# Gated cross-attention and expert layer on one core: the stacks of q and k stored in their final row order, and loaded 48 partitions at a time

## The chip, the cores and the metric

The kernel runs on one core of a Trainium2 chip. The metric is device microseconds for one execution. The kernel before took 2048.59 us (median of 3 runs, 2046.27 to 2051.76).

## What is computed

A batch of 64 sequences of 128 tokens with 256 features goes through a gated cross-attention with 16 heads of 16 features, and then through a gated layer of 8 experts, in which each expert takes its 32 best tokens of a sequence. Cut to what matters here:

```python
    x = x + jnp.tanh(g_xattn[0]) * _L0_xattn_ref(_layernorm(x, axis=-1), ctx_1024, mask_BxSxS2_ff1, ...)
    x = x + jnp.tanh(g_ffn[0]) * _L0_ffn_ref(_layernorm(x, axis=-1), ...)

    def _L0_xattn_ref(x, y, mask, Wq, bq, Wk, bk, Wv, bv, Wo, bo):
        q = x @ Wq.T + bq
        k = y @ Wk.T + bk
        v = y @ Wv.T + bv
        score = jnp.einsum('bqhd,bkhd->bhqk', q, k) / np.sqrt(HEAD)
        score = score + (1.0 - mask[:, None, :, :]) * -1000000000.0
        attn = jax.nn.softmax(score, axis=-1)
        out = jnp.einsum('bhqk,bkhd->bqhd', attn, v).reshape(B, Sq, D)
        return out @ Wo.T + bo
```

## The kernel before, in words

The program has three parts, one after the other: constants, `attention` and `moe` (the experts). Tiles of attention are named a_..., those of the experts e_..., in the profile. The change lies in attention alone.

Attention works on G = 16 groups of GB = 4 batches, T = 512 tokens. A group takes a round, and a round has U = 16 slots; a slot computes the scores of one batch and four heads. The order is written out by hand: `slots` calls each engine's `step(r, s, n)` for every round r and slot s, and each engine does in a slot what is due there. In slot s, TensorE computes the scores of the next slot (`scores`, L392), transposes the probabilities of two slots ago (L405), multiplies those of five slots ago with v (L413), and does one job of the table JOBS (L230): it transposes the normalised x, projects k (slots 2 and 3), q (4 and 5) and v, transposes and projects the output of an earlier group, and computes the gate's logits. VectorE masks the scores and takes their maximum (L564), ScalarE does the exponentials, GpSimd the normalisations and the parts of v.

A score is wanted with more precision than one pass over 16 features gives. q and k are split into a high part (written by ScalarE, L522 and L527) and a low part (by VectorE, L623 and L627), in kx and qx, two parts beside each other. For the scores the parts are stacked in the contraction: for each head of a pair (e = 0, 1), 48 partitions hold three times 16 features, from partition 64 e on, in qs as high, low, high, in kb as high, high, low (the table STACK, L227); kb is block-diagonal in e, so that one matmul does both heads of a pair. The stack has two halves, of two batches each, in buffers of their own (`qs[half]`, `kb[half]`).

Partitions change places on this way, so q and k go through scratch tensors in HBM. All DMAs are issued by SyncE (SP), in order, in its `step`:

- slots 4 and 5: a store of the k tile's chunk i (L311) once VectorE has split it; slots 6 and 7: the same for q. One store takes both parts of 128 partitions, 2 x 512 numbers each.
- slot 9: `spread_half(r, 0)` (L272): waits until all four stores of this round have landed, and then issues twelve loads, for each e and each of the three parts one of q and one of k, 16 partitions each.
- slot 12: x2 stored (L316); slot 14: xln stored (L319), after GpSimd has normalised it.
- slot 0 of the next round: x and ctx of the group after (L290, L293), then `spread_half(r - 1, 1)`, the other twelve loads. Slots 1 and 3: the mask (L299) and x again for the residual (L303).

TensorE waits for half 0 ahead of the scores of a group's first slot (which it computes in slot 15), and for half 1 eight slots later (L396). The rows of q and k in the scratch are those of the projection, head after head; the load picks out the heads with the right e:

```python
    heads_v = {"q": q_dram.rearrange("g x c (j e d) t -> g x e d (c j) t", e=2, d=DH), ...
    for e in range(2):
        for n in range(3):
            rows = slice(e * 64 + n * DH, e * 64 + (n + 1) * DH)
            sp.dma_start(raw(qs[half][rows]).rearrange("d c j t -> d (c j) t"), heads_v["q"][g % 2, STACK["q"][n], e][:, :, t])
```

Of the kernel before, what the change touches and what calls it, by code (L numbers as in the profile page):

```python
# [19 lines left out]
F32 = mybir.dt.float32  # L20
# [65 lines left out]
def raw(ap):  # L86

    return ap.bitcast(F32)
# [58 lines left out]
def attention(nc, c, a, x2_dram, xln_dram, q_dram, k_dram):  # L147
# [3 lines left out]
    with ExitStack() as ctx:  # L151
# [69 lines left out]
        mask_v = a["mask"].rearrange("(g b) q k -> g q b k", b=GB)  # L221
        x2_v = x2_dram.rearrange("(g b) p d -> g p b d", b=GB)
        xln_v = xln_dram.rearrange("(g b) p d -> g p b d", b=GB)
        heads_v = {"q": q_dram.rearrange("g x c (j e d) t -> g x e d (c j) t", e=2, d=DH),
                   "k": k_dram.rearrange("g x c (j e d) t -> g x e d (c j) t", e=2, d=DH)}

        STACK = {"q": (0, 1, 0), "k": (0, 0, 1)}  # L227

# [32 lines left out]
        @block.sync  # L261
        def _(sp):
            for name in WN:
                sp.dma_start(w[name][:], a[f"w{name}T"].rearrange("(c p) n -> p c n", p=P)).then_inc(w_loaded, 16)
            sp.dma_start(gateT[:], a["gateT"].rearrange("(c p) n -> p c n", p=P)).then_inc(const_loaded, 16)
            with nc.allow_non_contiguous_dma(reason="bias columns, once"):
                sp.dma_start(bqk[:, 0, :], a["bq"].rearrange("(c p) -> p c", p=P)).then_inc(const_loaded, 16)
                sp.dma_start(bqk[:, 1, :], a["bk"].rearrange("(c p) -> p c", p=P)).then_inc(const_loaded, 16)
                sp.dma_start(bvT[:], a["bv"].rearrange("(c p) -> p c", p=P)).then_inc(const_loaded, 16)
            sp.dma_start(bo[:], a["bo"].partition_broadcast(P)).then_inc(const_loaded, 16)  # L270

            def spread_half(g, half):  # L272
                sp.wait_ge(q_stored, 32 * (g + 1))
                sp.wait_ge(k_stored, 32 * (g + 1))
                if g:
                    sp.wait_ge(score_full, (g - 1) * U + (half + 1) * U // 2)
                t = slice(half * 2 * S, (half + 1) * 2 * S)
                for e in range(2):
                    for n in range(3):
                        rows = slice(e * 64 + n * DH, e * 64 + (n + 1) * DH)  # L280
                        sp.dma_start(raw(qs[half][rows]).rearrange("d c j t -> d (c j) t"), heads_v["q"][g % 2, STACK["q"][n], e][:, :, t]).then_inc(spread[half], 16)
                        sp.dma_start(raw(kb[half][rows, :, :, e, :]).rearrange("d c j t -> d (c j) t"), heads_v["k"][g % 2, STACK["k"][n], e][:, :, t]
                                     ).then_inc(spread[half], 16)

            def step(r, s, n):
                if s == 0:
                    if 0 <= r + 1 < G:
                        if r >= 0:
                            sp.wait_ge(xn_ready, (r + 1) * GB)
                        sp.dma_start(x_in[:], x_v[r + 1]).then_inc(x_loaded, 16)  # L290
                        if r >= 1:
                            sp.wait_ge(v_full, r * 2)
                        sp.dma_start(yT[:, (r + 1) % 2], y_v[r + 1]).then_inc(y_loaded[(r + 1) % 2], 16)  # L293
                    if 0 <= r - 1 < G:
                        spread_half(r - 1, 1)
                if s == 1 and 0 <= r < G:
                    if r:
                        sp.wait_ge(far_ready, r)
                    sp.dma_start(mask[:], mask_v[r]).then_inc(mask_loaded, 16)  # L299
                if s == 3 and 0 <= r - 2 < G:  # L300
                    if r > 2:
                        sp.wait_ge(x2_ready, (r - 2) * 2)
                    sp.dma_start(x_res[:], x_v[r - 2]).then_inc(xres_loaded, 16)  # L303
                for name, at, dram, tile, split, stored in (("k", 4, k_dram, kx, k_split, k_stored), ("q", 6, q_dram, qx, q_split, q_stored)):
                    if s in (at, at + 1) and 0 <= r < G:
                        i = s - at
                        if r >= 2:
                            for half in range(2):
                                sp.wait_ge(spread[half], 16 * 12 * (r - 1))
                        sp.wait_ge(split, r * 2 + i + 1)  # L310
                        sp.dma_start(dram[r % 2, :, i].rearrange("x p t -> p x t"), raw(tile[:, i])).then_inc(stored, 16)  # L311
                if s == 9 and 0 <= r < G:
                    spread_half(r, 0)
                if s == 12 and 0 <= r - 2 < G:
                    sp.wait_ge(x2_ready, (r - 1) * 2)
                    sp.dma_start(x2_v[r - 2], x2[:]).then_inc(x2_stored, 16)  # L316
                if s == 14 and 0 <= r - 2 < G:
                    sp.wait_ge(xln_ready, (r - 1) * GB)
                    sp.dma_start(xln_v[r - 2], xln[:]).then_inc(xln_stored, 16)  # L319

            sp.wait_ge(fixed, 3)
            slots(step)
            sp.wait_ge(x2_stored, 16 * G)
            sp.wait_ge(xln_stored, 16 * G)
# [61 lines left out]
        def _(pe):  # L386
# [5 lines left out]
            def scores(u):  # L392
                g, b, m = u // U, u % U // UB, u % UB
                half, ch, t = b // 2, m // 2, slice((b % 2) * S, (b % 2 + 1) * S)
                if u % (U // 2) == 0:
                    pe.wait_ge(spread[half], 16 * 12 * (g + 1))  # L396
                if u >= 2:
                    pe.wait_ge(negs_ready, u - 1)
                for i in range(2):
                    j = (m % 2) * 2 + i  # L400
                    end = nc.tensor.matmul(score_ps[u % 2][:, 2 * i:2 * i + 2, :], qs[half][:, ch, j, t], kb[half][:, ch, j, :, t],  # L401
                                           start=True, stop=True)
                end.then_inc(score_full, 1)
# [86 lines left out]
        def _(act):  # L490
# [20 lines left out]
            def read(kind, g, i):  # L511
                ps = bank(kind, g, i)
                if kind == "xnT":
                    act.wait_ge(xnT_full, g * 2 + i + 1)
                    if g:
                        act.wait_ge(q_full, g * 2)
                    nc.scalar.activation(xnT[:, i, :], ps[:], ACT.Copy).then_inc(xnT_out, 1)
                if kind == "k":
                    act.wait_ge(k_full, g * 2 + i + 1)
                    if g:  # L520
                        act.wait_ge(k_stored, 32 * g)
                    nc.scalar.activation(kx[:, i, 0, :], ps[:], ACT.Identity, bias=bqk[:, 1, i:i + 1]).then_inc(khi_ready, 1)  # L522
                if kind == "q":
                    act.wait_ge(q_full, g * 2 + i + 1)
                    if g:
                        act.wait_ge(q_stored, 32 * g)
                    nc.scalar.activation(qx[:, i, 0, :], ps[:], ACT.Identity, bias=bqk[:, 0, i:i + 1]).then_inc(qhi_ready, 1)  # L527
                if kind == "oT":
                    act.wait_ge(oT_full, g * 2 + i + 1)
                    if g:  # L530
                        act.wait_ge(wo_full, g * 2)
                    nc.scalar.activation(oT[:, i, :], ps[:], ACT.Identity, bias=bvT[:, i:i + 1]).then_inc(oT_out, 1)
                if kind == "v":
                    act.wait_ge(v_full, g * 2 + i + 1)
                    if g:
                        act.wait_ge(v_ready, (g - 1) * 2 + i + 1)
                    nc.scalar.activation(v32[:, i].rearrange("p b d -> p (b d)"), ps[:], ACT.Copy).then_inc(v32_ready, 1)
                if kind == "xlnT":
                    act.wait_ge(xlnT_full, g * 2 + i + 1)
                    if g:  # L540
                        act.wait_ge(lg_full, g)
                    nc.scalar.activation(xlnT[:, i, :], ps[:], ACT.Copy).then_inc(xlnT_out, 1)
                if kind == "lg":
                    act.wait_ge(lgx_ready, g + 1)
                    nc.scalar.activation(lgx[:], lg[:], ACT.Exp).then_inc(lg_out, 1)
# [741 lines left out]
def program(nc, a, y_dram):  # L1287
    x2_dram = nc.dram_tensor("x2_scratch", [B, S, D], F32, kind="Internal").ap()
    xln_dram = nc.dram_tensor("xln_scratch", [B, S, D], F32, kind="Internal").ap()
    q_dram = nc.dram_tensor("q_scratch", [2, 2, DC, P, T], F32, kind="Internal").ap()  # L1290
    k_dram = nc.dram_tensor("k_scratch", [2, 2, DC, P, T], F32, kind="Internal").ap()
    rows_in = nc.dram_tensor("rows_in", [G, P, E * DC * GB * K], F32, kind="Internal").ap()
    rows_out = nc.dram_tensor("rows_out", [B, E, K, D], F32, kind="Internal").ap()
    with ExitStack() as ctx:
# [29 lines left out]
```

## Time and profile before

| | us |
|---|---|
| median of 3 runs | 2048.59 |
| lowest and highest | 2046.27, 2051.76 |
| the profiled execution's own time | 2047.52 |
| its span, first to last instruction | 2045.8 |
| TensorE busy | 1808.4 |
| VectorE busy | 1536.8 |
| ScalarE busy | 1058.7 |
| GpSimd busy | 582.9 |

The profile is of one execution. A share is taken over the whole span, but the span has two stages with different limits: attention, to about the sixteenth of the 40 slices, and the experts. Matmuls are pipelined and their ends are modelled, so a busy TensorE is not one at its peak. The granted TensorE clock (PEclk) is given in tenths of full speed; it averages 0.931 here. The DMA row gives the mean busy share of the core's 16 DMA engines.

### The profile page before, as it was taken

The numbers are of one execution on the slowest core, as the hardware profiler recorded it, in microseconds if no ns is written. First come the engines' busy times: TensorE is split into PE (matmuls) and PEld (weight loads), VectorE is DVE, ScalarE is ACT, GpSimd is POOL, SyncE is SP. The second block draws the span as 40 slices with busy tenths as digits, with TensorE's granted clock in tenths as the row PEclk, the third lists the DMA queues.
The fourth block names the chain that finished last, engine by engine and source line by source line (L and its number), as shares of the span: only waits on it lengthen the run. The fifth ranks groups of instructions, "written<-read, shape, count | busy, mean of one in ns | idle before, by whom it ended". The sixth has DMA issues, their size and how long they took to land.

```text
span 2045.8 us, 36636 instructions
## 1 busy us (share of the span) xinstructions
PE 1808.4 (88%) x11912; PEld 1552.9 (76%) x11912; DVE 1536.8 (75%) x4747; ACT 1058.7 (52%) x2212; POOL 582.9 (28%) x647
## 2 busy tenths in 40 slices
PE   2588888988888885389999999999999999999994
PEld 1477676766676674378888888888888888888884
DVE  2699888898998885467776787776888766777654
ACT  1587777777777772434443445443444433444322
POOL 5344454555444533222120211211121110111000
PEclk9788989898889986689999999999999999999996
DMA  4999999999999972435353545535465443545315
GB/s 125 157 182 180 174 203 165 177 170 174 193 175 174 194 95 92 161 131 173 118 191 104 186 164 184 193 126 173 138 234 190 156 138 118 207 140 195 96 59 180
DMA packets 230124, 326.55 MB, mean 160 GB/s; under 512 B 17840, under 2 KB 182832, under 8 KB 227888
## 3 DMA queue, kind: packets, MB, share of 16 engines
q1 hardware_dynamic: 229936, 324.22, 64.7%
q8 instruction: 97, 1.59, 0.4%
q14 instruction: 91, 0.75, 0.2%
HBM read 231.88 MB, written 92.27 MB: 158 GB/s over the span
## 4 chain that ended last, share of the span: by engine, by line
PE 56%; DMA 1%; SPq 1%; POOL 1%; DVE 1%; ACT 0%; issue 0%; DVEq 0%; ACTq 0%
PE e_y L940 6%; PE e_y L939 6%; PE e_y L938 6%; PE e_g L921 6%; PE e_g L922 6%; PE e_g L923 6%; PE e_u L921 6%; PE e_u L923 6%; PE e_u L922 6%; PE e_beside L958 2%; PE e_beside L980 2%; POOL e_xlo L1113 1%; SPq L861 0%; PE e_beside L965 0%; DMA y<-e_cy 0%
## 5 line engine op out<-in xcount | busy, mean ns | idle before, releaser
L1086 ACT ACTIVATE e_hh<-e_g 128x512 f32<-128x512 f32 x256 | 153.1, 598 | 533.7 <-PE e_g L923 533.7
L501 ACT ACTIVATE a_prob<-a_negs,a_negmax 128x128 f32<-128x128 f32 x1024 | 326.2, 391 | 135.0 <-DVE a_negmax L573 133.2
L1263 DVE TENSOR_TENSOR e_hh<-e_u,e_hh 128x512 f32<-128x512 f32 x256 | 176.8, 691 | 288.3 <-PE e_u L923 287.5
L1107 POOL TENSOR_TENSOR e_xr<-e_xf,e_xr 128x256 fp32r<-128x256 f32 x128 | 108.8, 879 | 645.3 <-ACT e_xr L1009 645.3
L939 PE MATMUL e_y<-e_wlo,e_hhi 128*128 128x256 f32 x1024 | 289.7, 283 | 0.0
L940 PE MATMUL e_y<-e_whi,e_hlo 128*128 128x256 f32 x1024 | 289.5, 283 | 0.0
L938 PE MATMUL e_y<-e_whi,e_hhi 128*128 128x256 f32 x1024 | 288.5, 282 | 0.6 <-DVE e_hlo L1269 0.6
L1177 DVE TENSOR_TENSOR e_wlo<-e_stage,e_whi 128x1024 fp32r<-128x1024 f32 x192 | 242.9, 1266 | 3.6 <-ACT e_whi L1003 3.5
L401 PE MATMUL a_score<-a_kb,a_qs 128*128 128x256 f32 x512 | 163.7, 404 | 91.2 <-DVE a_negmax L573 64.5
L573 DVE CUSTOM_DVE_ANT_0 a_negs<-a_score,a_far 128x128 f32<-128x128 f32 x1024 | 234.1, 284 | 0.6 <-issue 0.5
L1003 ACT ACTIVATE e_whi<-e_stage 128x1024 fp32r<-128x1024 f32 x192 | 202.0, 1053 | 39.1 <-DMA e_stage<-wu 39.1
L921 PE MATMUL e_g<-e_xr,e_whi 128*128 128x512 f32 x512 | 204.9, 400 | 10.9 <-POOL e_xr L1107 10.9
L582 DVE TENSOR_TENSOR a_pT<-a_pT_ps,a_pT 128x512 f16<-128x512 f32 x256 | 175.9, 687 | 42.2 <-ACT a_pT L509 42.2
L938 PEld LDWEIGHTS e_y<-e_whi,e_hhi 128*128 128x128 f32 x1024 | 195.5, 191 | 10.8 <-DVE e_hlo L1269 0.8
L401 PEld LDWEIGHTS a_score<-a_kb,a_qs 128*128 128x128 f32 x512 | 96.1, 212 | 141.3 <-DVE a_negmax L573 66.8
L939 PEld LDWEIGHTS e_y<-e_wlo,e_hhi 128*128 128x128 f32 x1024 | 195.5, 191 | 9.9
L922 PE MATMUL e_g<-e_xr,e_whi 128*128 128x512 f32 x512 | 202.1, 395 | 0.0
L923 PE MATMUL e_g<-e_xr,e_wlo 128*128 128x512 f32 x512 | 200.2, 391 | 0.0
L921 PE MATMUL e_u<-e_xr,e_whi 128*128 128x512 f32 x512 | 199.8, 390 | 0.0
L923 PE MATMUL e_u<-e_xr,e_wlo 128*128 128x512 f32 x512 | 199.7, 390 | 0.0
L922 PE MATMUL e_u<-e_xr,e_whi 128*128 128x512 f32 x512 | 199.7, 390 | 0.0
L1269 DVE TENSOR_TENSOR e_hlo<-e_hh,e_hhi 128x512 fp32r<-128x512 f32 x256 | 189.3, 739 | 8.8
(140 smaller groups left out, 3829.0 us busy)
## 6 DMA issues: line engine op xcount, KB each, us to landing
e_stage<-wg SPq DMA_DIRECT2D x64, 512.0 KB, 6.2
e_stage<-wu SPq DMA_DIRECT2D x64, 512.0 KB, 5.2
e_stage<-wd SPq DMA_DIRECT2D x64, 512.0 KB, 5.4
a_qs<-q_scratch SPq DMA_DIRECT2D x192, 128.0 KB, 8.3
a_kb<-k_scratch SPq DMA_DIRECT2D x192, 128.0 KB, 8.9
k_scratch<-a_kx SPq DMA_DIRECT2D x32, 512.0 KB, 10.3
q_scratch<-a_qx SPq DMA_DIRECT2D x32, 512.0 KB, 6.8
rows_in<-e_gx SPq DMA_DIRECT2D x16, 1024.0 KB, 3.8
```

What stands on the lines that cost most here:

```text
L401: end = nc.tensor.matmul(score_ps[u % 2][:, 2 * i:2 * i + 2, :], qs[half][:, ch, j, t], kb[half][:, ch, j, :, t], start=True, stop=True)
L501: end = nc.scalar.activation(prob[:, u % 4, h, :], negs[:, u % 2, h, :], ACT.Exp, scale=-1.0, bias=negmax[:, u % 2, h:h + 1])
L573: end = nc.vector.tensor_tensor_reduce(out=negs[:, u % 2, h, :], in0=score_ps[u % 2][:, h, :], in1=far[:, g % 2, b, :], scale=1.0, scalar= ...
L921: nc.tensor.matmul(out, w1, xr[:, q % 2, 0, ch, :], start=(ch == 0), stop=False)
L922: nc.tensor.matmul(out, w1, xr[:, q % 2, 1, ch, :], start=False, stop=False)
L923: end = nc.tensor.matmul(out, w2, xr[:, q % 2, 0, ch, :], start=False, stop=(ch == DC - 1))
L938: nc.tensor.matmul(out, hhi[:, t % 2, of], w1, start=(j == 0 and n % 2 == 0), stop=False, skip_group_check=True)
L939: nc.tensor.matmul(out, hhi[:, t % 2, of], w2, start=False, stop=False, skip_group_check=True)
L940: end = nc.tensor.matmul(out, hlo[:, t % 2, of], w1, start=False, stop=(j == FC - 1), skip_group_check=True)
L1003: nc.scalar.activation(whi[:, w % RING, k, :], stage[:, z % STAGES, :], ACT.Copy).then_inc(w_hi, 1)
L1177: nc.vector.tensor_tensor(wlo[:, w % RING, k, :], stage[:, z % STAGES, :], whi[:, w % RING, k, :], ALU.subtract).then_inc(w_lo, 1)
L1269: nc.vector.tensor_tensor(hlo[:, t % 2, :], hh[:, t % 2, :], hhi[:, t % 2, :], ALU.subtract).then_inc(h_ready, 1)
```

## The change

The scratch tensors of q and k get a new layout: for each chunk c and each e, three parts n, then 16 features d, then the four heads j of the chunk with this e, then the tokens. That is the row order of the stack. Three things follow from it.

- The columns of Wq and Wk and the entries of their biases are permuted on the host (`by_pair`), so that a chunk's 128 rows come out of the projection as e, d, j instead of j, e, d: the rows of one e are 64 partitions beside each other.
- A chunk is stored by six DMAs instead of one: for each of the three parts of the stack and each e, 64 partitions of 512 numbers, 128 KB, into one unbroken stretch of the scratch. The part that stands twice in the stack is stored twice.
- A half is loaded by eight DMAs instead of twelve: for each chunk and each e one of q and one of k, 48 partitions of 4 x 256 numbers, 192 KB.

The semaphores' counts follow (192 instead of 32 for the stores of a round, 16 x 8 instead of 16 x 12 for a half). No other engine's instructions change.

```diff
-        heads_v = {"q": q_dram.rearrange("g x c (j e d) t -> g x e d (c j) t", e=2, d=DH),
-                   "k": k_dram.rearrange("g x c (j e d) t -> g x e d (c j) t", e=2, d=DH)}
+
+        write_v = {n: dram.rearrange("g c e n d j t -> g c n e (d j) t") for n, dram in (("q", q_dram), ("k", k_dram))}
+        read_v = {n: dram.rearrange("g c e n d j t -> g c e (n d) j t") for n, dram in (("q", q_dram), ("k", k_dram))}
...
             def spread_half(g, half):
-                sp.wait_ge(q_stored, 32 * (g + 1))
-                sp.wait_ge(k_stored, 32 * (g + 1))
+                sp.wait_ge(q_stored, 192 * (g + 1))
+                sp.wait_ge(k_stored, 192 * (g + 1))
...
-                for e in range(2):
-                    for n in range(3):
-                        rows = slice(e * 64 + n * DH, e * 64 + (n + 1) * DH)
-                        sp.dma_start(raw(qs[half][rows]).rearrange("d c j t -> d (c j) t"), heads_v["q"][g % 2, STACK["q"][n], e][:, :, t]).then_inc(spread[half], 16)
-                        sp.dma_start(raw(kb[half][rows, :, :, e, :]).rearrange("d c j t -> d (c j) t"), heads_v["k"][g % 2, STACK["k"][n], e][:, :, t]
-                                     ).then_inc(spread[half], 16)
+                for ch in range(DC):
+                    for e in range(2):
+                        rows = slice(e * 64, e * 64 + 3 * DH)
+                        sp.dma_start(raw(qs[half][rows, ch]), read_v["q"][g % 2, ch, e][:, :, t]).then_inc(spread[half], 16)
+                        sp.dma_start(raw(kb[half][rows, ch, :, e, :]), read_v["k"][g % 2, ch, e][:, :, t]).then_inc(spread[half], 16)
...
                         sp.wait_ge(split, r * 2 + i + 1)
-                        sp.dma_start(dram[r % 2, :, i].rearrange("x p t -> p x t"), raw(tile[:, i])).then_inc(stored, 16)
+                        for n, x in enumerate(STACK[name]):
+                            for e in range(2):
+                                sp.dma_start(write_v[name][r % 2, i, n, e], raw(tile[e * 64:(e + 1) * 64, i, x])).then_inc(stored, 16)
...
-    q_dram = nc.dram_tensor("q_scratch", [2, 2, DC, P, T], F32, kind="Internal").ap()
-    k_dram = nc.dram_tensor("k_scratch", [2, 2, DC, P, T], F32, kind="Internal").ap()
+    q_dram = nc.dram_tensor("q_scratch", [2, DC, 2, 3, DH, 4, T], F32, kind="Internal").ap()
+    k_dram = nc.dram_tensor("k_scratch", [2, DC, 2, 3, DH, 4, T], F32, kind="Internal").ap()
...
+    by_pair = np.arange(D).reshape(DC, 4, 2, DH).transpose(0, 2, 3, 1).reshape(D)
...
-        "wqT": n(L0_xattn_Wq).T, "wkT": n(L0_xattn_Wk).T, "wvT": n(L0_xattn_Wv).T, "woT": n(L0_xattn_Wo).T,
-        "bq": n(L0_xattn_bq), "bk": n(L0_xattn_bk), "bv": n(L0_xattn_bv), "bo": n(L0_xattn_bo),
+        "wqT": n(L0_xattn_Wq).T[:, by_pair], "wkT": n(L0_xattn_Wk).T[:, by_pair], "wvT": n(L0_xattn_Wv).T, "woT": n(L0_xattn_Wo).T,
+        "bq": n(L0_xattn_bq)[by_pair], "bk": n(L0_xattn_bk)[by_pair], "bv": n(L0_xattn_bv), "bo": n(L0_xattn_bo),
```

SyncE's order in the middle of a steady round, before, from the mask to the loads of half 0 (ten more like the last two follow); a row gives the line, the tile written and read, the shape on the SBUF side, and the semaphores waited for:

```order
L299 DMA a_mask<-mask 128x4x128 [waits a_far_ready]
L303 DMA a_x_res<-x 128x4x256 [waits a_x2_ready]
L311 DMA k_scratch<-a_kx 128x2x512 [waits a_k_split,a_spread1,a_spread0] x2
L311 DMA q_scratch<-a_qx 128x2x512 [waits a_q_split,a_spread1,a_spread0] x2
L281 DMA a_qs0<-q_scratch 16x8x256 [waits a_score_full,a_k_stored,a_q_stored]
L282 DMA a_kb0<-k_scratch 16x8x256
```

The same place after the change (six more like the last two follow):

```order
L299 DMA a_mask<-mask 128x4x128 [waits a_far_ready]
L303 DMA a_x_res<-x 128x4x256 [waits a_x2_ready]
L313 DMA k_scratch<-a_kx 64x512 [waits a_k_split,a_spread1,a_spread0]
L313 DMA k_scratch<-a_kx 64x512 x5
L313 DMA k_scratch<-a_kx 64x512 [waits a_k_split,a_spread1,a_spread0]
L313 DMA k_scratch<-a_kx 64x512 x5
L313 DMA q_scratch<-a_qx 64x512 [waits a_q_split,a_spread1,a_spread0]
L313 DMA q_scratch<-a_qx 64x512 x5
L313 DMA q_scratch<-a_qx 64x512 [waits a_q_split,a_spread1,a_spread0]
L313 DMA q_scratch<-a_qx 64x512 x5
L282 DMA a_qs0<-q_scratch 48x4x256 [waits a_score_full,a_k_stored,a_q_stored]
L283 DMA a_kb0<-k_scratch 48x4x256
```

Nothing has moved past anything else: each store has become a run of six, of which the first waits for the split, and the loads behind them still wait for all of the stores.

## Rows read from the trace of the kernel before

**Rows 1.** The page's head and its DMA row, 40 equal slices, tenths.
```profile
span 2045.8 us, 36636 instructions
...
DMA  4999999999999972435353545535465443545315
```
**Rows 2.** Two rounds: stretch, length, busy PE PEld DVE ACT POOL, PEclk, DMA share, GB/s.
```profile
326.00:372.00 46.00, 38.57 (x315) 31.15 (x316) 40.98 (x217) 34.96 (x96) 23.23 (x27) 0.93 1.02 178
372.00:418.00 46.00, 40.09 (x312) 32.61 (x311) 40.64 (x213) 33.93 (x93) 22.18 (x25) 0.89 0.99 179
```
**Rows 3.** Waits: who for whom, us in total, times, longest us.
```profile
PE a_score L401 <- DMA a_kb<-k_scratch: 26.5, 4, 17.2
```
**Rows 4.** TensorE's timeline, attention: start, us, work, [idle before, releaser].
```profile
60.89 1.23 PE L401 MATMUL a_score<-a_kb,a_qs 128*128 128x256 f32 x4 [17.15 <-DMA a_kb<-k_scratch]
...
78.48 0.80 PE L401 MATMUL a_score<-a_kb,a_qs 128*128 128x256 f32 x2 [2.84 <-DMA a_kb<-k_scratch]
...
101.62 0.80 PE L401 MATMUL a_score<-a_kb,a_qs 128*128 128x256 f32 x2 [4.40 <-DMA a_kb<-k_scratch]
...
325.92 0.63 PE L429 MATMUL a_m_ps<-keep_id,a_xln 128*128 128x128 f32 x4 [1.68 <-POOL a_xln L345]
...
348.48 0.51 PE L401 MATMUL a_score<-a_kb,a_qs 128*128 128x256 f32 x2 [2.13 <-DMA a_kb<-k_scratch]
...
371.37 1.09 PE L429 MATMUL a_m_ps<-keep_id,a_xln 128*128 128x128 f32 x4 [1.08 <-POOL a_xln L345]
...
417.92 0.63 PE L429 MATMUL a_m_ps<-keep_id,a_xln 128*128 128x128 f32 x4 [1.68 <-POOL a_xln L345]
418.30 0.49 PE L401 MATMUL a_score<-a_kb,a_qs 128*128 128x256 f32 x2
...
463.39 1.09 PE L429 MATMUL a_m_ps<-keep_id,a_xln 128*128 128x128 f32 x4 [1.09 <-POOL a_xln L345]
```
**Rows 5.** DMA issues: count, KB each, median us to landing.
```profile
a_qs<-q_scratch SPq DMA_DIRECT2D x192, 128.0 KB, 8.3
...
k_scratch<-a_kx SPq DMA_DIRECT2D x32, 512.0 KB, 10.3
```
**Rows 6.** SyncE's timeline: the first round's stores and loads, then a steady round's.
```profile
35.75 2.08 SPq L311 DMA_DIRECT2D k_scratch<-a_kx  x2
39.30 2.78 SPq L311 DMA_DIRECT2D q_scratch<-a_qx  x2
44.55 0.33 SPq L281 DMA_DIRECT2D a_qs<-q_scratch  x1
...
45.40 0.43 SPq L281 DMA_DIRECT2D a_qs<-q_scratch  x1
45.87 0.43 SPq L282 DMA_DIRECT2D a_kb<-k_scratch  x1
...
399.54 0.32 SPq L281 DMA_DIRECT2D a_qs<-q_scratch  x1
```
**Rows 7.** Busy time by stretch (columns as above): stack loads alone, full-width transfers, 32-partition stores.
```profile
46.00:60.00 14.00, 0.00 (x0) 0.00 (x0) 0.00 (x0) 0.00 (x0) 8.55 (x10) 0.56 1.17 112
332.00:346.00 14.00, 13.29 (x105) 8.98 (x104) 13.33 (x68) 12.86 (x34) 0.00 (x0) 1.00 1.18 115
152.00:161.00 9.00, 9.00 (x61) 5.86 (x60) 8.79 (x42) 8.39 (x23) 0.00 (x0) 1.00 1.17 149
349.00:353.00 4.00, 2.61 (x22) 2.20 (x21) 2.71 (x20) 2.03 (x6) 2.89 (x5) 0.81 1.05 401
61.00:63.00 2.00, 2.00 (x9) 1.79 (x10) 1.27 (x13) 0.24 (x1) 0.00 (x0) 0.50 1.06 369
353.50:356.50 3.00, 3.00 (x16) 2.60 (x14) 2.81 (x15) 2.31 (x7) 2.82 (x5) 0.77 0.13 48
1057.40:1058.90 1.50, 1.50 (x11) 1.35 (x10) 0.76 (x2) 1.07 (x2) 0.00 (x0) 1.00 0.93 191
1058.90:1059.70 0.80, 0.80 (x8) 0.80 (x7) 0.73 (x3) 0.00 (x0) 0.00 (x0) 1.00 1.02 277
```

More of the change, by code:

```diff
@@ L303, in step @@
                     sp.dma_start(x_res[:], x_v[r - 2]).then_inc(xres_loaded, 16)
-                for name, at, dram, tile, split, stored in (("k", 4, k_dram, kx, k_split, k_stored), ("q", 6, q_dram, qx, q_split, q_stored)):
+                for name, at, tile, split, stored in (("k", 4, kx, k_split, k_stored), ("q", 6, qx, q_split, q_stored)):
                     if s in (at, at + 1) and 0 <= r < G:
@@ L308, in step @@
                             for half in range(2):
-                                sp.wait_ge(spread[half], 16 * 12 * (r - 1))
+                                sp.wait_ge(spread[half], 16 * 8 * (r - 1))
                         sp.wait_ge(split, r * 2 + i + 1)
-                        sp.dma_start(dram[r % 2, :, i].rearrange("x p t -> p x t"), raw(tile[:, i])).then_inc(stored, 16)
+                        for n, x in enumerate(STACK[name]):
+                            for e in range(2):
+                                sp.dma_start(write_v[name][r % 2, i, n, e], raw(tile[e * 64:(e + 1) * 64, i, x])).then_inc(stored, 16)
                 if s == 9 and 0 <= r < G:
@@ L395, in scores @@
                 if u % (U // 2) == 0:
-                    pe.wait_ge(spread[half], 16 * 12 * (g + 1))
+                    pe.wait_ge(spread[half], 16 * 8 * (g + 1))
                 if u >= 2:
@@ L520, in read @@
                     if g:
-                        act.wait_ge(k_stored, 32 * g)
+                        act.wait_ge(k_stored, 192 * g)
                     nc.scalar.activation(kx[:, i, 0, :], ps[:], ACT.Identity, bias=bqk[:, 1, i:i + 1]).then_inc(khi_ready, 1)
@@ L525, in read @@
                     if g:
-                        act.wait_ge(q_stored, 32 * g)
+                        act.wait_ge(q_stored, 192 * g)
                     nc.scalar.activation(qx[:, i, 0, :], ps[:], ACT.Identity, bias=bqk[:, 0, i:i + 1]).then_inc(qhi_ready, 1)
```

## Prediction

> **What bounds the kernel now.** I read four views, from the coarse to the fine. The page first: the span of 2045.8 us falls into an attention stage (the first 16 of 40 slices, some 800 us) and an expert stage [rows 1]. The change touches only the first, and in it the sixteen DMA engines are busy nine tenths or more in nearly every slice. That looks like a DMA-bound stage, and the second view corrects it. In two successive rounds of 46 us (one round is one group of four batches), DMA moves about 178 GB/s at a share near 1, but VectorE is also busy 41 us and TensorE 38 to 40 us [rows 2]. A full queue only costs time where an engine waits for it, so the third view is the list of waits: TensorE waits for the loads into the stacks 26.5 us in all, in four waits, the longest 17.2 us [rows 3]. The fourth view, TensorE's timeline, says where these lie [rows 4]: 17.15 us ahead of the first scores at 60.89, 2.84 us at 78.48, 4.40 us at 101.62, 2.13 us at 348.48. The first three belong to the filling of the pipeline. The fourth is worth a closer look: the round in which it stands runs from 325.92 to 371.37, which is 45.45 us, and the next round but one, which has no such wait, runs from 417.92 to 463.39, 45.47 us. So 2 us of delay at this place vanished again before the round was over. After 102 us the loads are **just in time**: nothing is to be had there, but only a little more DMA work has room.
>
> **What the loads and stores cost now.** A load of the stack moves 128 KB to 16 partitions, a store 512 KB from 128 partitions [rows 5]. While only such loads run, the engines move 112 to 115 GB/s (149 in the best stretch), while the 128-partition stores run at 401 and other 128-partition loads at 369 [rows 7]; the engines count as busy nearly all the time in every one of these stretches (share 0.93 to 1.18). So it is the shape, not the number of bytes, that makes the loads long. A half (twelve loads, 1,573 kB) takes 1,573 / 112 = 14.0 us, or 13.7 us at 115. The four stores of a round (2,097 kB) take 5.2 us at 401.
>
> **The change, part by part.** *Issues.* SP issues one DMA in 0.47 us (45.40 to 45.87) [rows 6]. A round has 4 stores and 24 loads now, 24 and 16 after: 12 more, 5.6 us of SP. SP's queue is free of other work while it waits for the splits and for the stores to land, so I cost this at nothing by itself; it becomes a floor for the stores: six issues take 2.8 us, so a chunk of 786 kB cannot go faster than 279 GB/s. Behind the stores in SP's order stand the loads of half 0, which wait for them anyway; behind those the stores of x2 and xln, which wait for later work.
>
> *Loads.* The bytes are the same, 1,573 kB a half, in eight loads of 48 partitions instead of twelve of 16. No row shows 48 partitions. Bounds: not better than now, 112 GB/s; at the other end three times as many partitions, 3 x 115 = 345, close to the 369 of a full-width load. The nearest row is a store from 32 partitions, which runs at 191 while one pair of such stores is under way [rows 7], and the best stretch of the 16-partition loads, 149. I take the middle of these, **170 GB/s: 9.25 us a half**, 4.8 us (first round) or 4.4 us less than now.
>
> *Stores.* The high part is now stored twice, so a chunk grows from 524 to 786 kB, and a store has 64 partitions. Bounds: 401, as the full-width stores; 191, as the 32-partition stores of the expert stage (L847) start. Those come in fours and read the lower two quarters of the partitions and then the upper two, and with the second pair the rate rises to 277 [rows 7]. The stores of the change alternate sides with every issue. I take **215 GB/s: 3.66 us a chunk, 14.6 us a round** against 5.2 now.
>
> The Trainium skill ("DMA: Bandwidth & Descriptors", Rules for kernel authors) speaks against this change: two transfers to disjoint partition halves serialize, and one 128-partition transfer should be used. By it the stores stay at the 191 of the first stretch, 4.12 us a chunk; the rise to 277 in [rows 7] speaks against full serialization. The sum below would then be +5.7 in place of +2.0, still within what I call no change.
>
> *First round.* Now the first store is issued at 35.75, the first load at 44.55, the scores start at 60.89 [rows 4, 6]: 16.34 us, of which 14.04 is data and 2.30 fixed. After the change: the last store (its issues end at 42.08 now, 1.1 us of fixed time besides its data) has landed at 35.75 + 1.1 + 14.6 = 51.5; plus 2.30 + 9.25 the scores start at 63.0, **2.1 later**. Half 1 follows behind x and ctx (1,049 kB at 369: 2.8 us): 63.0 + 2.8 + 9.25 + 0.7 = 75.8 (the 0.7 makes the same sum give 78.48 for now). TensorE needs it 14.75 us after the start (78.48 - 2.84 - 60.89), at 77.8: the wait of 2.84 is gone, and we are 0.7 ahead. Half 0 of the second group: 75.8 + 0.7 (mask) + 14.6 + 0.9 + 11.55 = 103.6 against 101.62 now (the same sum, with 78.48, 5.2 and 16.34, gives 101.6). **+2.0 us** remain when the pipeline is full.
>
> *Steady rounds.* Now: loads 27.4, stores 5.2, the other 2,884 kB of a round 7.8 at 369, and a gap of some 3 us between the last store's data and the first load's (the stretch at 48 GB/s) [rows 7]: 43.4 of 46.0. After: 18.5 + 14.6 + 7.8 + 3.0 = 43.9. **It fits.** Half 1 comes 4.4 us sooner. For half 0 the stores start those 4.4 sooner and last 9.4 longer, so its first load is issued near 404.5 instead of 399.54 [rows 6], and the half has landed at 404.5 + 2.3 + 9.25 = 416.1 instead of 399.54 + 2.3 + 13.7 = 415.5; it is wanted at 418.30 [rows 4]. The cover that is left is 2 us a round, and once it is gone, each further microsecond is paid in each of about 13 rounds. The 2.13 at 348.48 goes, and was worth nothing. The sum is +2.0 on the profiled execution's 2047.52, and that execution stands 1.1 under the median of the runs, 2048.59: I say **2050 us**, no change (0.3%, 6.1 us, is about what a measurement of this kernel can tell).
>
> **The rivals.** *DMA becomes the bound (slower).* One mechanism: stores plus loads of a round exceed 46.0 - 10.8 = 35.2 us, and half 0 lands after 418.3. With the lower rows, stores at 191 (16.5) and loads at 149 (21.1), the round is 48.4, 2.4 too long: 13 x 2.4 = 31, and by the sums of the first rounds another 9.7: 2047.5 + 41 = 2088. For it: the stores at 191 are a row, and the loads have never passed 149. Against: the 277, and three times as many partitions.
>
> *Wider loads run no faster (the change does not do what it says).* If the rate of 112 belongs to the 1 KB rows read out of the scratch and not to the partitions written, loads stay at 27.4, the round is 52.8, 6.8 too long: 13 x 6.8 = 88, the start adds 16: 2152. Against: a load of x into 128 partitions also has rows of 1 KB and is among the transfers at 369.
>
> *Both get faster than I take (faster).* Loads at twice the present rate (230, 6.8 us) and stores at the issue floor (2.8 us a chunk): first scores at 57.7, the second half 6.0 ahead, and the wait of 4.40 gone: -10.4, 2037. No more can be won, since no later wait is worth anything.
>
> **How the numbers follow.** Forecast, the round fits and the start moves by less than 6 us: 0.52. DMA the bound: 0.24. Loads no faster: 0.06. Both faster: 0.18. So faster 0.18, same 0.52, slower 0.30. The forecast's own range is 2043 to 2056. For eight in ten it must reach to the fast rival, 2037, and into the slower one up to about half of its excess, 2070; that leaves out the loads at 112 and the worse half of the slower case.
>
> **What would show it.** Right: while only the loads of the stacks run, 150 to 200 GB/s; during the stores 190 to 250; first scores between 61 and 65 us; the wait at the second half gone, one near 7 us at the third; rounds of 46 us; SP's first load of half 0 some 5 us later in the round. Wrong: a wait for a stack at the end of every round, rounds of 47 us or more (the stores or loads slower than taken), or a first score well ahead of 60 us (both faster).

## The result, and the profile after

The change makes the kernel a little faster: 2042.09 us (median of 18 runs, 2037.64 to 2046.91) against 2048.65 us (18 runs, 2042.16 to 2052.53), ratio 0.9969, interval 0.996 to 0.9979. The profiled execution took 2042.32 us. The forecast was 2050, no change, with 2043 to 2056 as its own range.

The page's head and its DMA row, as in [rows 1], for the kernel after:

```profile
span 2040.6 us, 36828 instructions
...
DMA  5999999999999952444453546544465434545315
```

The transfers first. Waits of TensorE for the stacks, after, as in [rows 3]:

```profile
PE a_score L403 <- DMA a_kb<-k_scratch: 25.2, 2, 22.2
```

TensorE's timeline, after, as in [rows 4]:

```profile
66.12 1.22 PE L403 MATMUL a_score<-a_kb,a_qs 128*128 128x256 f32 x4 [22.22 <-DMA a_kb<-k_scratch]
...
105.81 0.79 PE L403 MATMUL a_score<-a_kb,a_qs 128*128 128x256 f32 x2 [2.95 <-DMA a_kb<-k_scratch]
...
326.19 0.63 PE L431 MATMUL a_m_ps<-keep_id,a_xln 128*128 128x128 f32 x4 [1.66 <-POOL a_xln L347]
...
371.13 0.63 PE L431 MATMUL a_m_ps<-keep_id,a_xln 128*128 128x128 f32 x4 [1.66 <-POOL a_xln L347]
...
415.99 1.09 PE L431 MATMUL a_m_ps<-keep_id,a_xln 128*128 128x128 f32 x4 [1.07 <-POOL a_xln L347]
```

SyncE's timeline, after, as in [rows 6]:

```profile
35.80 7.56 SPq L313 DMA_DIRECT2D k_scratch<-a_kx  x12
43.41 7.68 SPq L313 DMA_DIRECT2D q_scratch<-a_qx  x12
52.92 0.62 SPq L282 DMA_DIRECT2D a_qs<-q_scratch  x1
53.59 0.60 SPq L283 DMA_DIRECT2D a_kb<-k_scratch  x1
...
402.82 0.57 SPq L282 DMA_DIRECT2D a_qs<-q_scratch  x1
```

Busy time by stretch, after: two rounds as in [rows 2], then the stores and the loads of the first round, as in [rows 7]:

```profile
326.20:371.10 44.90, 38.78 (x312) 31.32 (x312) 40.51 (x215) 34.41 (x94) 22.56 (x26) 0.92 0.97 208
371.10:416.00 44.90, 38.33 (x313) 30.72 (x313) 40.44 (x215) 34.46 (x94) 22.69 (x26) 0.93 0.95 206
37.00:52.00 15.00, 6.48 (x23) 3.65 (x21) 3.85 (x12) 2.57 (x4) 10.15 (x11) 0.87 0.95 204
57.00:65.00 8.00, 0.00 (x0) 0.00 (x0) 0.00 (x0) 0.00 (x0) 0.00 (x0) 0.50 1.16 146
```

Two things stand out, of opposite sign. The first scores are **5.2 us later** (60.89, now 66.12). And a round, which took 45.5 and 46.55 us by turns in [rows 4], takes **44.9** in the two above: at 415.99 the lead of the kernel before has turned into a lag of 1.9 us (417.92 there), and after 800 us the change is some 6 us ahead. The second was not forecast. Where does it come from? Thirteen rounds (between the same transposes of xln), before:

```profile
143.20:735.20 592.00, 508.91 (x4057) 412.52 (x4058) 528.44 (x2767) 446.41 (x1207) 289.17 (x320) 0.91 1.01 178
```

and after:

```profile
146.80:729.30 582.50, 509.09 (x4056) 414.07 (x4057) 522.79 (x2767) 446.04 (x1207) 288.38 (x320) 0.91 0.96 205
```

9.5 us shorter. TensorE, ScalarE and GpSimd are as busy as before and TensorE's clock is the same; VectorE, with the same 2767 instructions, is busy **5.65 us less**. What shrinks on TensorE is its waiting. In these stretches it waits as follows for `a_negmax` (the row maxima of the masked scores, made by VectorE) and for the stacks, before:

```profile
PE a_score L401 <- DVE a_negmax L573: 51.9, 61, 1.9
...
PE a_score L401 <- DMA a_kb<-k_scratch: 2.1, 1, 2.1
```

and after, with no wait for the stacks:

```profile
PE a_score L403 <- DVE a_negmax L575: 45.5, 59, 1.8
```

That is 6.4 us less behind VectorE, and the 2.13 at 348.48 in [rows 4] gone. VectorE's groups of instructions tell which of them is shorter. Before:

```profile
L598 DVE TENSOR_TENSOR a_on<-a_osum,a_rinv 128x128 f32<-128x128 f32 x128 | 55.3, 432 | 20.2 <-PE a_m_ps L429 8.1 <-DVE a_osum L592 0.5
```

After:

```profile
L575 DVE CUSTOM_DVE_ANT_0 a_negs<-a_score,a_far 128x128 f32<-128x128 f32 x1024 | 234.1, 283 | 0.6 <-issue 0.5
...
L600 DVE TENSOR_TENSOR a_on<-a_osum,a_rinv 128x128 f32<-128x128 f32 x128 | 48.9, 382 | 19.0 <-PE a_m_ps L431 6.9 <-DVE a_osum L594 0.5
```

`a_on`, the product that ends the values of eight heads, has fallen from 432 to 382 ns; other groups, like `a_negs` (284 before), have not moved. Its own times explain the mean: 0.29 us in seven cases of ten, up to 0.93 in the others. VectorE's timeline before has one of the long ones:

```profile
406.40 0.85 DVE L598 TENSOR_TENSOR a_on<-a_osum,a_rinv 128x128 f32<-128x128 f32 x1
```

and GpSimd's timeline shows beside which work it ran, and when that round's work began (before):

```profile
392.95 0.62 POOL L353 TENSOR_SCALAR a_far<-a_mask 128x512 f32<-128x512 f32 x1 [17.96 <-DMA a_mask<-mask]
394.30 2.83 POOL L357 TENSOR_TENSOR a_x_res<-a_x_res,a_bo 128x256 f32<-128x256 f32 x4 [0.72 <-DMA a_x_res<-x]
...
405.95 1.16 POOL L380 TENSOR_TENSOR a_v<-a_vr,a_v 128x512 bf16<-128x512 f32 x1
```

`a_on` ended at 407.25, 0.14 us after GpSimd's TENSOR_TENSOR. That is the pattern: in the thirteen rounds before, all 29 long ones (over 0.32 us) of 103 began while GpSimd ran a two-input operation or a cast beside it; those that met work on v, whose instructions the timeline shows one by one, ended 0.13 to 0.15 us after the instruction that they met; the 24 that began during GpSimd's TENSOR_SCALAR (normalise) took 0.29 each. But of these 24, 21 began 0.53 us or more after the TENSOR_SCALAR did, and 3 within its first 0.06. One that begins in between is held up too, as two of 27 show after the change; here is the longer one:

```profile
668.84 1.21 POOL L347 TENSOR_SCALAR a_xn<-a_x_in,a_mv,a_rstd 128x256 f32<-128x256 f32 x1
...
668.97 0.56 DVE L600 TENSOR_TENSOR a_on<-a_osum,a_rinv 128x128 f32<-128x128 f32 x1
```

After the change GpSimd begins 4 us earlier:

```profile
389.02 0.62 POOL L355 TENSOR_SCALAR a_far<-a_mask 128x512 f32<-128x512 f32 x1 [14.26 <-DMA a_mask<-mask]
390.44 2.78 POOL L359 TENSOR_TENSOR a_x_res<-a_x_res,a_bo 128x256 f32<-128x256 f32 x4 [0.80 <-DMA a_x_res<-x]
```

Mask and x_res are not part of the change, but stand in the same queue behind the loads of half 1, which are now shorter: the mask lands 10.8 us after its issue, by the table of DMA issues after (13.5 before):

```profile
a_mask<-mask SPq DMA_DIRECT2D x16, 256.0 KB, 10.8
```

So `a_on` loses less time to GpSimd's work, with 27 long cases instead of 29, and shorter ones: summed over the cases above 0.32 us, what it takes beyond 0.29 is 13.65 us in thirteen rounds before and 8.50 after, 5.15 of VectorE's 5.65.

### The profile page after: what moved, and what is told of

It is laid out like the page before. It is cut to its first block, busy times and chain, and to the rows that moved or that the text cites. A ratio compares the mean times of both kernels' runs of the same rounds, so it can differ in the third digit from the quotient of the medians.

```text
span 2040.6 us, 36828 instructions
## 1 busy us (share of the span) xinstructions
PE 1807.5 (89%) x11912; PEld 1552.9 (76%) x11912; DVE 1532.2 (75%) x4747; ACT 1058.0 (52%) x2212; POOL 581.7 (29%) x647
## 4 chain that ended last, share of the span: by engine, by line
PE 57%; DMA 1%; SPq 1%; POOL 1%; DVE 1%; issue 0%; ACT 0%; DVEq 0%; ACTq 0%
PE e_y L942 6%; PE e_y L941 6%; PE e_y L940 6%; PE e_g L923 6%; PE e_g L924 6%; PE e_g L925 6%; PE e_u L923 6%; PE e_u L925 6%; PE e_u L924 6%; PE e_beside L960 2%; PE e_beside L982 1%; POOL e_xlo L1115 1%; SPq L863 0%; DMA y<-e_cy 0%; PE e_beside L967 0%
```

## The experiments

From here **theory G**: the rounds are shorter because GpSimd's work moved, away from `a_on`. **Theory H**: because half 1 of the stack itself lands sooner.

**Mask and x_res first (kernel before).** In step 0, ahead of the loads of half 1:

```diff
+                    if 0 <= r < G:
+                        if r:
+                            sp.wait_ge(far_ready, r)
+                        sp.dma_start(mask[:], mask_v[r]).then_inc(mask_loaded, 16)
+                    if 0 <= r - 2 < G:
...
+                        sp.dma_start(x_res[:], x_v[r - 2]).then_inc(xres_loaded, 16)
                     if 0 <= r - 1 < G:
                         spread_half(r - 1, 1)
```

> The kernel before, with one edit: SP issues the loads of mask and x_res (786 kB, about 2 us of data) ahead of the twelve loads of half 1 instead of behind them. So GpSimd gets its work earlier than in either kernel, and half 1 of the stack lands some 2 us later than before. Theory G (the change wins its 0.7 us a round because mask and x_res land 4 us sooner behind the faster loads, and GpSimd's work then lies elsewhere beside VectorE's): the mean round falls from 46.0 to about 45.3 or less, total near 2040 (ratio 0.996), `a_on` on VectorE near 382 ns. Theory H (it wins them because half 1 itself lands sooner): half 1 now comes 2 us later still, the wait at the first scores of half 1 grows to 2 to 3 us in every round, rounds of 47 to 48, total 2060 to 2075.

Measured 2066.03 us, ratio 1.0099 (1.0085 to 1.0113). `a_on` fell to 392 ns, as G says, but the total went as H says. TensorE's waits in 141 to 750 us of this kernel name the price:

```profile
PE a_score L401 <- DMA a_kb<-k_scratch: 26.1, 12, 3.8
```

Twelve waits at half 1, 26.1 us in all; its mean round of 46.8 would be 44.8 if each of them could be taken off whole. Half 1 has no slack of 2 us, so this edit brings the gain of G and pays more than that for it; it doesn't decide between the two.

**Ctx behind half 1 (kernel before).**

```diff
-                        if r >= 1:
-                            sp.wait_ge(v_full, r * 2)
-                        sp.dma_start(yT[:, (r + 1) % 2], y_v[r + 1]).then_inc(y_loaded[(r + 1) % 2], 16)
                     if 0 <= r - 1 < G:
                         spread_half(r - 1, 1)
+                    if 0 <= r + 1 < G:
+                        if r >= 1:
+                            sp.wait_ge(v_full, r * 2)
+                        sp.dma_start(yT[:, (r + 1) % 2], y_v[r + 1]).then_inc(y_loaded[(r + 1) % 2], 16)
```

> The kernel before, with one edit: SP issues the load of ctx (512 KB, 1.4 us of data) behind the twelve loads of half 1 instead of ahead of them. Half 1 lands 1.4 us sooner, mask and x_res when they did. Theory H: about a third of the change's shift of half 1, so 0.2 to 0.5 us a round are won, total 2042 to 2046. Theory G: rounds as before, 46.0, total 2048 to 2049. Neither theory expects a cost: ctx is wanted only in the next round.

Measured 2044.22 us, ratio 0.9993 (0.9981 to 1.0006): no difference that counts, by the interval at most 3.9 us. It is not clean either: `a_on` fell to 403 ns in its profile, so GpSimd's work had shifted here too. Inconclusive.

**GpSimd held (kernel after).** Loads and stores as in the change, GpSimd's start where it was:

```diff
                     pool.wait_ge(mask_loaded, (r + 1) * 16)
+                    if r >= 1:
+                        pool.wait_ge(score_full, U * (r - 1) + U // 2 + 1)
```

> The kernel with the change, with one more wait: GpSimd starts its work on the mask (far) only when TensorE has done the first scores of half 1, near 22 us into a round, where it started in the kernel before, instead of near 18. All loads and stores stay as in the change. Theory G: the gain of the steady rounds is lost, rounds of 45.9 to 46, total 2050 to 2053 (the 4.2 us that the start costs are then seen), `a_on` back near 430 ns. Theory H: rounds stay at 45.2, total 2041 to 2043.

Measured 2046.22 us, ratio to the kernel before 1.0001 (0.9989 to 1.0013): **the gain of the total is gone**, with every transfer of the change in place. GpSimd's timeline of this kernel, in the round that begins at 374.3:

```profile
396.31 0.63 POOL L357 TENSOR_SCALAR a_far<-a_mask 128x512 f32<-128x512 f32 x1 [18.39 <-PE a_score L405]
```

22.0 us into the round, as before (392.95 less 371.37: 21.6; in the change 17.9). Its group of `a_on` and its thirteen rounds:

```profile
L602 DVE TENSOR_TENSOR a_on<-a_osum,a_rinv 128x128 f32<-128x128 f32 x128 | 53.1, 415 | 19.0 <-PE a_m_ps L433 6.8 <-DVE a_osum L596 0.5
```

```profile
147.80:735.20 587.40, 509.87 (x4057) 414.01 (x4057) 526.61 (x2767) 447.09 (x1207) 288.97 (x320) 0.90 0.95 203
```

In the profile 4.9 of the 9.5 us come back, 3.8 of them in VectorE's busy time. The other 4.6 stay won, and the late start takes as much (147.8, where the kernel before has 143.2). The mean round is 45.2 and `a_on` takes 415 ns; G had named 45.9 to 46 and near 430. H had named 45.2, but as the change's own round, which is 44.8 (582.5 over thirteen). The absolute time lies between what the two theories named, beside runs of the kernel before with a median of 2047.71; the ratio, 1.0001 where the change has 0.9969, is nearer to G. So GpSimd's timing alone is worth about half of the rounds' gain here, and this run leaves the other half open.

**The reciprocals in PSUM (kernel before, and after).** If `a_on` is held up because both its operands lie in SBUF, one of them in PSUM should free it. The eight reciprocals of a pair fit into columns of its bank that nothing uses:

```diff
-                nc.vector.reciprocal(rinv[:, half, :], o[:, :, 3 * DH:VP].rearrange("p h n -> p (h n)")).then_inc(rinv_ready, 1)
+                inv = o_ps[p % 2][:, 8 * VP:8 * VP + 8]
+                nc.vector.reciprocal(inv, o[:, :, 3 * DH:VP].rearrange("p h n -> p (h n)")).then_inc(rinv_ready, 1)
...
-                                        rinv[:, half, :].unsqueeze(2).to_broadcast([P, 8, DH]), ALU.mult).then_inc(on_ready, 1)
+                                        inv.unsqueeze(2).to_broadcast([P, 8, DH]), ALU.mult).then_inc(on_ready, 1)
```

> The kernel before; the eight reciprocals of a pair stand in the spare columns of the pair's PSUM bank instead of in SBUF, so that VectorE's `a_on` reads one operand from PSUM. Loads, stores and GpSimd's work are untouched. Theory G in its sharper form (the change won its steady rounds because GpSimd's two-input operations, moved 4 us, stretch `a_on` from 0.29 us to 0.8 less often, 26.5 to 17.3 cases over half of 13 rounds): `a_on` is then 0.3 to 0.4 us whatever GpSimd does, rounds of 44.6 to 44.9 instead of 45.5, total 2034 to 2040 without any change of the transfers. Theory H (half 1 of the stack landing sooner is what counted): at most 2 us of the total, 2046 to 2048. If an operand in PSUM does not stop the stretch: `a_on` as before, 2048.

> The kernel with the change and the same edit of the reciprocals. Theory G: without collisions the position of GpSimd's work no longer counts, rounds of about 44.5 here and in the run on the kernel before, so only the start's 4 to 5 us are left between the two: this one is 0 to 5 us slower than that one, 2036 to 2042. Theory H: the change's gain is kept, this one is 6 us faster than that one, 2036 or less.

Measured: 2035.31 us on the kernel before (ratio 0.9941, 0.992 to 0.9962), 2035.48 on the change (0.9944, 0.9924 to 0.9964), both against the kernel before. **With the collisions gone, the change makes no difference that could be told**, where H named 6 us. On the kernel before with the edit, the group of `a_on` and the thirteen rounds:

```profile
L599 DVE TENSOR_TENSOR a_on<-a_osum,a_o_ps 128x128 f32<-128x128 f32 x128 | 36.9, 289 | 22.2 <-PE a_m_ps L429 10.0 <-DVE a_osum L593 0.5
```

```profile
143.40:720.00 576.60, 496.49 (x4056) 402.99 (x4056) 518.30 (x2767) 445.66 (x1207) 287.99 (x320) 0.93 1.02 183
```

On the change with the edit:

```profile
146.80:722.10 575.30, 503.45 (x4057) 410.50 (x4057) 518.25 (x2767) 446.13 (x1207) 288.51 (x320) 0.91 0.96 206
```

`a_on` takes 289 ns whatever GpSimd does. Of the 9.5 us between the kernels 1.3 are left in these profiles, and VectorE is busy the same time in both. The two are not quite alike, though: TensorE's granted clock is 0.93 in the first and 0.91 in the second, and it is busy 7 us less in the first. By the times, equal totals with a start that is still 3.4 us later (146.8, 143.4) leave the change some 3 us of its own in the rounds, and the spread of six runs each makes that uncertain by about 3. So theory H may claim a few us of the 9.5, not most of them. The shorter rounds do press on the stacks: once the pipeline is full, TensorE waits for them six times on the kernel before, 7.7 us in all (one wait of 2.1 without the edit), and twice on the change, 0.3.

**Copies merged (kernel after).** The part that is stored twice, in one DMA:

```diff
-                        for n, x in enumerate(STACK[name]):
-                            for e in range(2):
-                                sp.dma_start(write_v[name][r % 2, i, n, e], raw(tile[e * 64:(e + 1) * 64, i, x])).then_inc(stored, 16)
+                        twice, once = {"q": (slice(0, 3, 2), 1), "k": (slice(0, 2), 2)}[name]
+                        for e in range(2):
+                            rows = slice(e * 64, (e + 1) * 64)
+                            sp.dma_start(write_v[name][r % 2, i, twice, e].rearrange("n p t -> p n t"),
+                                         raw(tile[rows, i, 0]).unsqueeze(1).to_broadcast([64, 2, T])).then_inc(stored, 16)
+                            sp.dma_start(write_v[name][r % 2, i, once, e], raw(tile[rows, i, 1])).then_inc(stored, 16)
```

> The kernel with the change, the two stores of the high part of a chunk made one DMA that reads the 64 rows twice (256 KB): 16 stores a round instead of 24, the same bytes, the same 64 partitions. If the stores are bound by SP's issue (128 KB per 0.63 us are 208 GB/s, and 197 to 211 were seen), a chunk takes 2.5 us instead of 3.8, the rate is near 300 GB/s, the four chunks take 10 us, first scores near 61 instead of 66.1, total near 2037. If the 64 partitions bound them (205 GB/s whatever the size of a store), the issue of the larger stores stretches to 1.2 us, first scores stay at 66, total 2042.

Measured 2040.75 us, ratio 0.9971 (0.9962 to 0.9981): not to be told from the change by time. Its stores, by stretch:

```profile
37.00:49.00 12.00, 5.44 (x20) 3.25 (x18) 3.13 (x11) 2.50 (x4) 8.33 (x9) 0.87 0.99 243
```

243 GB/s with 16 issues, where 24 issues gave 204, with the same bytes and partitions: the change's stores were held by SyncE's issues (128 KB per 0.63 us are 208), and the next limit, at 243, is not the issue alone (the 256 KB stores now take up to 1.1 us to issue). The first scores came at 61.85, 27.0 us after the first store instead of 30.3. Some 3 us of the start come back, less than the 5 forecast.

**Both edits on the change.** The diffs are the two above.

> The change with merged copies (16 stores a round) and the edit of the reciprocals: the version that should be best by either theory. About 2 us faster than the change with the edit alone (first scores at 61 to 63 instead of 64 to 66): 2034 to 2039.

Measured **2030.97 us, ratio 0.9919** (0.9897 to 0.994), better than either kernel and 4.5 us better than the change with the reciprocals alone, where about 2 were expected. The start accounts for it: the first transposes of xln taken above come at 142.5 us instead of 146.8.

**What set the rate of the loads.** Three kernels measure the loads alone. First, each load of 48 partitions cut into three of 16:

```diff
-                        rows = slice(e * 64, e * 64 + 3 * DH)
...
+                        for n in range(3):
+                            rows, of = slice(e * 64 + n * DH, e * 64 + (n + 1) * DH), slice(n * DH, (n + 1) * DH)
+                            sp.dma_start(raw(qs[half][rows, ch]), read_v["q"][g % 2, ch, e][of, :, t]).then_inc(spread[half], 16)
+                            sp.dma_start(raw(kb[half][rows, ch, :, e, :]), read_v["k"][g % 2, ch, e][of, :, t]).then_inc(spread[half], 16)
```

> The kernel with the change, its scratch and its stores, but each load of 48 partitions cut into three of 16 (64 KB each, 24 a half), from the same rows in the same order. If the number of partitions sets the rate, loads fall back to the 112 to 115 GB/s of before, a half takes 14 us, the round 15.5 + 28 + 7.8 + 3 = 54 us, total near 2170. If the new row order gave the rate, loads stay at 145 to 165 or at the floor of the issues (64 KB per 0.45 us, 145), total 2045 to 2080.

Measured 2204.77 us, slower than both theories said. SyncE's timeline and the stretch in which only loads run:

```profile
53.01 0.59 SPq L284 DMA_DIRECT2D a_kb<-k_scratch  x1
53.64 0.59 SPq L283 DMA_DIRECT2D a_qs<-q_scratch  x1
```

```profile
54.00:68.00 14.00, 0.00 (x0) 0.00 (x0) 0.00 (x0) 0.00 (x0) 0.54 (x1) 0.50 0.37 102
```

64 KB every 0.635 us are 103 GB/s, and the DMA share is 0.37: it was the issue that was measured, not the loads. Hence two further kernels. In one, ScalarE issues the loads of k (SyncE those of q, as above):

```diff
+            def spread_k(g, half):
+                act.wait_ge(q_stored, 192 * (g + 1))
+                act.wait_ge(k_stored, 192 * (g + 1))
...
+                            nc.scalar.dma_start(raw(kb[half][rows, ch, :, e, :]), read_v["k"][g % 2, ch, e][of, :, t]).then_inc(spread[half], 16)
```

> The other half of the same question; again the time of the whole means little (ScalarE now issues half of the loads and waits for the stores). The change's scratch and stores, the loads cut into 16 partitions of 64 KB, those of q issued by SP and those of k by ScalarE, so that the issues (0.635 us each in one queue) allow 206 GB/s. Read in the first round, where only the loads run. If the number of partitions sets the rate: at most 115 GB/s. If the order of the rows does: 145 to 200.

In the other the loads keep 48 partitions, and the rows of the scratch lie apart as before (its stores, cut into 16 partitions each, follow that order):

```diff
-        read_v = {n: dram.rearrange("g c e n d j t -> g c e (n d) j t") for n, dram in (("q", q_dram), ("k", k_dram))}
+        read_v = {n: dram.rearrange("g c e j n d t -> g c e (n d) j t") for n, dram in (("q", q_dram), ("k", k_dram))}
```

> A measurement of the loads alone; the time of the whole means nothing, since the stores are cut into 16-partition pieces of 32 KB, 96 a chunk pair, and are slow. The loads are the change's (48 partitions, 192 KB, four rows of 1 KB a partition), but the scratch is laid out so that the four rows of a partition are 96 KB apart and neighbouring partitions 2 KB, as in the kernel before (64 KB and 2 KB), instead of 2 KB and 8 KB. Read in the first round, in the stretch where only the loads of half 0 run. If the number of partitions sets the rate: 145 to 165 GB/s, as in the change. If the order of the rows does: 112 to 115, as before.

Loads alone, 16 partitions from two queues:

```profile
56.00:67.00 11.00, 0.00 (x0) 0.00 (x0) 0.00 (x0) 0.60 (x1) 3.57 (x4) 0.50 1.17 117
```

Loads alone, 48 partitions with rows far apart:

```profile
83.00:92.00 9.00, 0.00 (x0) 0.00 (x0) 0.00 (x0) 0.00 (x0) 0.00 (x0) 0.50 1.15 162
```

117 is the 112 to 115 of before, 162 is the change's rate or better. **The partitions set the rate, not the order of the rows.** The loads differ in size too, 64 and 192 KB, but those of 128 KB ran at 112 to 115 before. And 16 partitions are not tied to 117: [rows 7] has 149 in one stretch, and from 72.0 to 76.5 of the two-queue kernel, where the second half's loads of q and k no longer run side by side, it is 162. Why is open. (The totals, 2286.88 and 2474.55 us, belong to the slow issues and stores of these two kernels.)

## Why the prediction was wrong

*The step that failed* is the one on the steady rounds: "After 102 us the loads are just in time: nothing is to be had there", and with it "No more can be won, since no later wait is worth anything". It priced a sooner transfer by TensorE's waits for that transfer. For half 1 this was nearly right: a few us of the 9.5 at most are its own (the wait of 2.13 that went; 1.3 between the profiles without collisions). But the loads of mask and x_res stand behind half 1 in SyncE's queue. They came 4 us sooner, GpSimd started 4 us sooner, and VectorE, busy 41 of 46 us in [rows 2], lost less time to it. I took those 41 us as given; the single times of `a_on`, 0.29 us in seven cases of ten and up to 0.93 in the others, would have shown that part of them was waiting. Together this gave 9.5 us over thirteen rounds, where the forecast had 0.

The Trainium skill ("SBUF — State Buffer", Who interferes with whom) says that a VectorE instruction with two SBUF inputs contends with a GpSimd instruction that reads SBUF, and that one with at most one SBUF input, outside the two-port modes, does not. The runs agree for GpSimd's two-input operations (`a_on` ends 0.13 to 0.15 us after them), for its TENSOR_SCALAR (0.56 us in the line at 668.97) and for the operand in PSUM (289 ns). The Trainium skill ("SBUF — State Buffer", SBUF: two separate sides) adds that whichever starts first has the shared pair for the whole instruction. There the measurement differs: 21 times before the change `a_on` began during a TENSOR_SCALAR, 0.53 us or more after its start, and took 0.29.

*The start was mis-sized.* The forecast put the first scores at 63.0 and +2.0 us on the filled pipeline. Measured: 66.12, outside the 61 to 65 named in advance, and 3.6 us late at the first transposes of xln taken above (143.2, now 146.8). Stores: 204 GB/s where 215 was taken, bounded by issues of 0.63 us where I had 0.47, so the first load was issued at 52.92, where the forecast had 51.5. Loads: 146 GB/s where 170 was taken, so 13.2 us from the first issue to the scores instead of 11.55. The direction of both rates was right. For the loads the cause was too, the partitions; the stores were held by their issues. The loads fall just under the 150 to 200 named in advance, the stores within 190 to 250. The wait at the second half went, as forecast. At the third it is 2.95 us where near 7 was forecast, since TensorE arrives later. From the first scores to this wait it takes 36.7 us (66.12 to 102.86), as it did before with the wait of 2.84 in between (60.89 to 97.22, 36.3). The wait that went was not won, and the forecast of near 7 had counted on it.

The rule that spoke against the change, in the Trainium skill ("DMA: Bandwidth & Descriptors", Rules for kernel authors), would have left the stores at 191, on which two halves of the partitions serialize. The trace has 204, and 243 when there are fewer issues. That is more than 191, so the halves do not serialize fully here, and still far below the 401 of the 128-partition stores in [rows 7].

*Rounds.* DMA as the bound did not come: the share is 0.95 to 0.97 in two rounds of the change and no wait for a stack stands after 106 us. The first load of half 0 is issued 31.7 us into the round (402.82 less 371.13) instead of 28.2 (399.54 less 371.37): 3.5 later, where some 5 was forecast. The rival that forecast 2037 had the sign, but for another reason; it expected all of its gain at the start, which in fact cost time. The balance, by one profile each: 3.6 us lost at the start, 9.5 won in thirteen rounds, 5.9 net, and 5.2 between the two spans.

*What stays open.* `a_on` explains 5.15 of the 9.5 us as busy time of VectorE. On TensorE the 9.5 are waits, at the same clock: 6.4 for `a_negmax`, 2.1 for the stack, the rest in small pieces. How 5.15 us of VectorE become 6.4 of TensorE, and how much is half 1's own, no run settles: the profiles without collisions leave 1.3 us at unequal clocks, the one with GpSimd held 4.6. Without collisions the kernel before gains by another path, too: TensorE is busy 12.4 us less in its thirteen rounds, at a granted clock of 0.93 instead of 0.91.

## What to carry to other kernels

A transfer can be worth more than the waits on its own data: look at what stands behind it in its queue, and ask which engine will start sooner and beside whose work it will then run. An instruction whose single times differ as much as those of `a_on` here may be waiting inside its busy time; look at them before you take a busy share as a floor. Here one operand moved into PSUM gained more (0.9941) than the change of all transfers (0.9969), and made the latter's advantage vanish.

## What the runs showed of the hardware

- VectorE's product of two SBUF operands (128x128) takes 0.29 us alone, up to 0.93 beside a GpSimd TENSOR_TENSOR, and 0.56 and 0.35 in the two cases in which it began 0.13 and 0.34 us after a TENSOR_SCALAR; with one operand in PSUM it stays at 0.29.
- With only half 0's loads under way, those to 16 partitions ran at 112 GB/s with rows far apart (before) and 117 with rows near; those to 48 at 162 with rows far apart and 146 with rows near.
- The time of an issue isn't given by its transfer. SyncE's load of the mask, untouched by the change, takes 0.43 us to issue before and 0.59 after (379.13 and 378.29 us), and the loads of 192 KB are 0.65 us apart in the change and 0.49 in the kernel with the far rows. What sets it stays open.
